# Layer 0 attention: q and k projected once per four heads, laid out through memory, the next batch's projections placed in the pooling stage

**Trace summary.** How to read it: one execution, slowest core, us unless ns; L and a number is a source line. 1 busy time by engine, 2 the same in 40 slices (tenths; PEclk the granted TensorE clock), 3 DMA queues, 4 the chain that set the end, 5 groups by cost and what they waited for, 6 DMA issues and landing times. The chain is left out here.

```text
span 1669.2 us, 22724 instructions
## 1 busy us (share of the span) xinstructions
PE 1411.0 (85%) x7732; PEld 711.3 (43%) x7732; DVE 985.4 (59%) x1662; ACT 797.4 (48%) x1142; POOL 469.6 (28%) x521
## 2 busy tenths in 40 slices
PE   5987987897866989999459888874999989989988
PEld 1334333334323456666225545541444444444433
DVE  4755856756535779989857777742434344444444
ACT  2823824724624898888414434331424434434443
POOL 1310710801703762222068999800000000000000
PEclk7997998988977999999769999997989999989999
DMA  7990020000003541111332212112100010010000
GB/s 251 286 83 1 22 95 0 25 0 0 27 0 92 168 152 46 55 54 34 107 115 87 73 40 70 41 25 75 73 1 1 0 63 0 0 64 1 0 13 13
DMA packets 84430, 94.06 MB, mean 56 GB/s; under 512 B 33334, under 2 KB 67782, under 8 KB 82806
## 3 DMA queue, kind: packets, MB, share of 16 engines
q1 hardware_dynamic: 75942, 75.70, 17.8%
q0 software_dynamic: 5328, 15.62, 2.7%
q10 hardware_dynamic: 3072, 1.58, 0.4%
HBM read 57.06 MB, written 29.45 MB: 52 GB/s over the span
## 5 line engine op out<-in xcount | busy, mean ns | idle before, releaser
L2644 DVE SCALAR_TENSOR_TENSOR c_h_lo<-ps,c_h_hi 128x512 f16<-128x512 f32 x96 | 65.9, 690 | 149.0 <-ACT c_h_hi L2530 148.9
L1400 DVE TENSOR_SCALAR_CACHE_REDUCE below<-mag_w,trial 128x2048 bf16<-128x2048 f32 x62 | 145.3, 2344 | 1.6 <-DVE trial L1392 0.2
L2044 DVE TENSOR_REDUCE l_mx<-ps 128x1 f32<-128x128 f32 (+3 forms) x256 | 112.6, 484 | 55.0 <-PE ps L1798 54.1
L1323 ACT ACTIVATE rows<-mag_w,trial 128x2048 bf16<-128x2048 f32 x62 | 124.3, 2006 | 34.2 <-DVE trial L1392 31.6
L2530 ACT ACTIVATE c_h_hi<-ps 128x512 f16<-128x512 f32 x96 | 57.1, 596 | 151.5 <-PE ps L2365 151.5
L1939 ACT ACTIVATE l_prob<-ps 128x1280 f32<-128x1280 f32 x64 | 79.2, 1237 | 97.6 <-PE ps L1821 86.7
L878 POOL TENSOR_TENSOR prob<-prob,causal 128x256 f32<-128x256 f32 x64 | 52.1, 815 | 224.7 <-DVE prob L722 223.2
L2363 PE MATMUL ps<-c_h_hi,net_hi 128*128 128x512 f16 x256 | 101.7, 397 | 9.1 <-DVE c_h_lo L2719 6.0
L2364 PE MATMUL ps<-c_h_lo,net_hi 128*128 128x512 f16 x256 | 101.5, 396 | 0.0
L2365 PE MATMUL ps<-c_h_hi,net_lo 128*128 128x512 f16 x256 | 101.0, 395 | 0.0
L2715 DVE TENSOR_TENSOR c_h_f<-gelu,p_b 128x512 f32<-128x512 f32 x64 | 44.2, 692 | 89.8 <-ACT gelu L2571 89.8
(11 more groups left out here) (428 smaller groups left out, 3723.4 us busy)
## 6 DMA issues: line engine op xcount, KB each, us to landing
slots<-rows SPq DMA_DIRECT2D x1, 17280.0 KB, 66.9
w_first<-in_experts SPq DMA_DIRECT2D x48, 256.0 KB, 3.4
x_row<-slots SPq DMA_DIRECT2D x39, 128.5 KB
w_hi<-routed_out SPq DMA_DIRECT2D x8, 512.0 KB, 8.3
l_spread<-rec_d SPq DMA_DIRECT2D x16, 256.0 KB, 5.1
type_stage<-in_type_wi SPq DMA_DIRECT2D x4, 1024.0 KB, 5.0
type_stage<-in_type_wo SPq DMA_DIRECT2D x4, 1024.0 KB, 7.0
prob<-in_l_up SPq DMA_DIRECT2D x1, 2304.0 KB, 8.6
```

The source lines that it names most:

```text
L1323: act.activation(marks, mag[2][:, :], ACT.Sign, bias=trial[:, 2 + i:3 + i].bitcast(F32), scale=-1.0, accum_out=count[:, 2 + i:3 + i]).then ...
L1400: dve.tensor_scalar(below[:, :], values[:, :], limit, 0.0, ALU.is_lt, ALU.add, accum_out=into).then_inc(counted, 1)
L2044: dve.tensor_reduce(mx[:, p % 2, qt, a:a + 1], ps[:, tile % 3, 0:qt * P + P], AX, ALU.max).then_inc(row_max, 1)
L2644: dve.scalar_tensor_tensor(h_lo[:, q % 4, :], ps[:, q % 4, :], 0.0, h_hi[:, q % 4, :], ALU.max, ALU.subtract).then_inc(h_lo_done, 1)
```

**Old kernel.**

| what | us |
|---|---|
| time, median of 3 runs | 1670.78 |
| profiled execution: its own time / its span | 1671.48 / 1669.2 |
| PE, ACT, DVE, POOL busy over the span | 1411.0, 797.4, 985.4, 469.6 |
| batch 0: first exponential of a head starts / last one starts | 51.78 / 91.01 |
| batch 1: the same | 168.25 / 210.97 |
| batch 2: the same | 287.14 / 331.42 |
| batch 3: the same | 407.24 / 451.03 |
| one exponential (ACT L584), one clip (DVE L722) | 1.24, 0.95 |
| one mask multiplication on GpSimd (POOL L878 or L880), one send (POOL L892) | 0.82, 1.18 |
| one DVE multiplication of 128x256 float32 (L785) | 0.42 |
| transfer that fills the rows with zeros: 17280 KB | 66.9 |

**Computes.**

```python
c_q = x @ W_DQ                      # 256 -> 64
Qc = (c_q @ W_UQ).reshape(B, S, N_HEADS, D_H).transpose(0, 2, 1, 3)
Qr = rope((c_q @ W_QR).reshape(B, S, N_HEADS, D_HR).transpose(0, 2, 1, 3))
c_kv = x @ W_DKV
Kc = (c_kv @ W_UK).reshape(B, S, N_HEADS, D_H).transpose(0, 2, 1, 3)
Kr = rope((x @ W_KR)[:, None, :, :])           # one for all heads
V = (c_kv @ W_UV).reshape(B, S, N_HEADS, D_H).transpose(0, 2, 1, 3)
scores = jnp.clip(jnp.einsum('bhqd,bhkd->bhqk', Q, K), -80.0, 80.0)
scores = jnp.where(causal, scores, -jnp.inf)
weights = jax.nn.softmax(scores / sqrt(24), axis=-1)
out = einsum('bhqk,bhkd->bhqd', weights, V) ... @ W_O
```

**Patch.** The up-projections of q and k are packed so that 128 output rows hold four heads of 32 rows; `project` runs four times per batch and not sixteen, all into PSUM banks 6 and 7. ScalarE and VectorE leave a high and a low part in `compact`, which is written to a tensor in memory and read back by eight transfers per group of four heads as the padded stacks. The four projections of the next batch stand between the steps of pooling and routing; those of batch 0 stand before its heads. One of the two mask multiplications moves from GpSimd to VectorE. The zero fill of the rows is split in two, a quarter early and the rest after batch 0's stacks, from another source tile, and only GpSimd waits for it. The packed weights are 1536 columns wide and not 4608, `sel_rope_q` 512 and not 2048.

```diff
-    q_hi = sb("q_hi", [P, 2, S], F16)
-    k_hi = sb("k_hi", [P, 2, S], F16)
-    q_st = sb("q_st", [P, 2, S], F16)
-    k_st = sb("k_st", [P, 2, S], F16)
+    compact = sb("compact", [P, 2, 2, 2, S], F16)
+    q_st = sb("q_st", [P, 2, 4, S], F16)
+    k_st = sb("k_st", [P, 2, 4, S], F16)
+    clean = mag[0][:, 0:D].bitcast(F16)[:, None, :]
...
+    stacks_d = nc.dram_tensor("stacks_d", (2, H * 32, 2, S), F16, kind="Internal").ap()
...
+        CLEAR_AT = (0, SLOT_TILES // 4, SLOT_TILES)
+
+        def clear_slots(n):
+
+            tiles = slice(CLEAR_AT[n], CLEAR_AT[n + 1])
+            sp.dma_start(slots[tiles, :, 0:2 * D].rearrange("i p n -> p i n"),
+                         clean[:, :, :].to_broadcast([P, tiles.stop - tiles.start, 2 * D])).then_inc(slots_clear, 16)
+
+        def write_compact(b, c):
+
+            sp.wait_ge(qk_done, b * 2 * NG + 2 * c + 2)
+            if not (type(b) is int and b == 0):
+                sp.wait_ge(stack_in[c % 2], (2 * b - 1 + c // 2) * 128)
+            for i in range(2):
+                sp.dma_start(stacks_d[i, c * P:c * P + P, :, :], compact[:, c % 2, i, :, :]).then_inc(compact_out[c % 2], 16)
+
+        def read_stacks(b, g):
+
+            sp.wait_ge(compact_out[g % 2], (2 * b + g // 2 + 1) * 32)
+            if g >= 2:
+                sp.wait_ge(pe_s, b * H + 4 * (g - 2) + 4)
+            elif not (type(b) is int and b == 0):
+                sp.wait_ge(pe_s, b * H)
+            for i, (st, parts) in enumerate(((q_st, (0, 0, 1, 1)), (k_st, (0, 1, 0, 1)))):
+                for n, part in enumerate(parts):
+                    sp.dma_start(st[32 * n:32 * n + 32, g % 2, :, :],
+                                 stacks_d[i, g * P:g * P + P, part, :].rearrange("(h r) s -> r h s", h=4)).then_inc(stack_in[g % 2], 16)
+
+        def stacks(b):
+
+            write_compact(b, 0)
+            read_stacks(b, 0)
+            write_compact(b, 1)
+            read_stacks(b, 1)
+            write_compact(b, 2)
+            write_compact(b, 3)
+            read_stacks(b, 2)
+            read_stacks(b, 3)
+
+        sp.wait_ge(v_clear, 5)
+        clear_slots(0)
         sp.wait_ge(norm_done, DC)
         load_adapter(1)
-        sp.wait_ge(v_clear, 4)
+        stacks(0)
+        clear_slots(1)
         sp.wait_ge(consts_in, ALL_CONSTS)
-        sp.dma_start(slots[:, :, 0:2 * D].rearrange("i p n -> p i n"),
-                     rows[:, 0:1, 0:2 * D].to_broadcast([P, SLOT_TILES, 2 * D])).then_inc(slots_clear, 16)
         sp.dma_start(slots[:, :, 2 * D:ROW].bitcast(U32).rearrange("i p n -> p i n"),
                      spare_row[:, :, None], allow_slow_non_contiguous=True).then_inc(slots_clear, 16)
-        with sp.Fori(2, B) as b:
-            sp.wait_ge(norm_done, b * DC)
-            load_adapter(b)
+        for b in range(1, B - 1):
+            sp.wait_ge(norm_done, (b + 1) * DC)
+            load_adapter(b + 1)
+            stacks(b)
+        stacks(B - 1)
...
-        def project(b, h):
-
-            bank = 2 * (h % 2)
-            if h >= 2:
-                pe.wait_ge(qk_done, b * 2 * H + 2 * (h - 2) + 2)
-            pe.matmul(ps[:, bank, :], w_up_hi[:, UQ + h * P:UQ + h * P + P], cq[:, :], start=True, stop=False)
-            pe.matmul(ps[:, bank, :], w_up_lo[:, UQ + h * P:UQ + h * P + P], cq[:, :], start=False, stop=False)
-            pe.matmul(ps[:, bank, :], sel_rope_q[:, h, :], qr_hi[:, :], start=False, stop=False)
-            pe.matmul(ps[:, bank, :], sel_rope_q[:, h, :], qr_lo[:, :], start=False, stop=True).then_inc(pe_q, 1)
-            pe.matmul(ps[:, bank + 1, :], w_up_hi[:, UK + h * P:UK + h * P + P], ck[:, :], start=True, stop=False)
-            pe.matmul(ps[:, bank + 1, :], w_up_lo[:, UK + h * P:UK + h * P + P], ck[:, :], start=False, stop=False)
-            pe.matmul(ps[:, bank + 1, :], sel_rope_k[:, :], kr[:, :], start=False, stop=True).then_inc(pe_k, 1)
+        def project(b, c):
+
+            if c == 0:
+                pe.wait_ge(kr_done, b + 1)
+                pe.wait_ge(qr_hi_done, b + 1)
+                pe.wait_ge(qr_lo_done, b + 1)
+                pe.wait_ge(v_done, b * 2 + 2)
+            else:
+                pe.wait_ge(qk_done, b * 2 * NG + 2 * c)
+            at = c * P
+            pe.matmul(ps[:, 6, :], w_up_hi[:, UQ + at:UQ + at + P], cq[:, :], start=True, stop=False)
+            pe.matmul(ps[:, 6, :], w_up_lo[:, UQ + at:UQ + at + P], cq[:, :], start=False, stop=False)
+            pe.matmul(ps[:, 6, :], sel_rope_q[:, c, :], qr_hi[:, :], start=False, stop=False)
+            pe.matmul(ps[:, 6, :], sel_rope_q[:, c, :], qr_lo[:, :], start=False, stop=True).then_inc(pe_q, 1)
+            pe.matmul(ps[:, 7, :], w_up_hi[:, UK + at:UK + at + P], ck[:, :], start=True, stop=False)
+            pe.matmul(ps[:, 7, :], w_up_lo[:, UK + at:UK + at + P], ck[:, :], start=False, stop=False)
+            pe.matmul(ps[:, 7, :], sel_rope_k[:, :], kr[:, :], start=False, stop=True).then_inc(pe_q, 1)
 
         def scores(b, h):
 
-            pe.wait_ge(qk_done, b * 2 * H + 2 * h + 2)
+            g = h // 4
+            if h % 4 == 0:
+                pe.wait_ge(stack_in[g % 2], (2 * b + g // 2 + 1) * 128)
             if h >= 1:
                 pe.wait_ge(exp_done, b * H + h)
             for kt in range(NT):
                 n = S - kt * P
-                mm = pe.matmul(sc_ps[:, S_AT[kt]:S_AT[kt] + n], k_st[:, h % 2, kt * P:kt * P + P],
-                               q_st[:, h % 2, kt * P:S], start=True, stop=True)
+                mm = pe.matmul(sc_ps[:, S_AT[kt]:S_AT[kt] + n], k_st[:, g % 2, h % 4, kt * P:kt * P + P],
+                               q_st[:, g % 2, h % 4, kt * P:S], start=True, stop=True)
...
+            pe.wait_ge(masked_low, b * H + 4 * g + 4)
...
-        def begin_heads(b):
-            pe.wait_ge(kr_done, b + 1)
-            pe.wait_ge(qr_hi_done, b + 1)
-            pe.wait_ge(qr_lo_done, b + 1)
-            pe.wait_ge(v_done, b * 2 + 2)
-            project(b, 0)
-            project(b, 1)
-
         def heads(b):
             for h in range(H):
-                if 1 <= h < H - 1:
-                    project(b, h + 1)
...
-        begin_heads(0)
+        for c in range(NG):
+            project(0, c)
+        pe.wait_ge(qk_done, 2 * NG)
...
-            pool(b)
-            pe.wait_ge(v_done, (b + 1) * 2 + 2)
+            turn_shares(b)
+            project(b + 1, 0)
+            pool(b, 0)
+            project(b + 1, 1)
+            pool(b, 1)
+            project(b + 1, 2)
             route(b)
+            project(b + 1, 3)
+            pe.wait_ge(qk_done, (b + 2) * 2 * NG)
             token_rows(b)
-            pe.wait_ge(rt, b * RT + 1)
-            begin_heads(b + 1)
...
-        def high_parts(b, h):
-            act.wait_ge(pe_q, b * H + h + 1)
-            act.activation(q_hi[:, h % 2, :], ps[:, 2 * (h % 2), :], ACT.Copy).then_inc(qk_hi, 1)
-            act.wait_ge(pe_k, b * H + h + 1)
-            act.activation(k_hi[:, h % 2, :], ps[:, 2 * (h % 2) + 1, :], ACT.Copy).then_inc(qk_hi, 1)
+        def high_parts(b, c):
+            if not (type(b) is int and b == 0 and c < 2):
+                act.wait_ge(compact_out[c % 2], (2 * b + c // 2) * 32)
+            for i in range(2):
+                act.wait_ge(pe_q, b * 2 * NG + 2 * c + i + 1)
+                act.activation(compact[:, c % 2, i, 0, :], ps[:, 6 + i, :], ACT.Copy).then_inc(qk_hi, 1)
...
-                if h + 1 < H:
-                    high_parts(b, h + 1)
...
+                if ahead:
+                    high_parts(b + 1, m)
...
-            act.wait_ge(slots_clear, 32)
+            pool_keep(b, True)
+            high_parts(b + 1, 2)
+            high_parts(b + 1, 3)
             keep_rows(b)
             route(b)
-            high_parts(b + 1, 0)
...
-        def split_stacks(b, h):
-            dve.wait_ge(qk_hi, b * 2 * H + 2 * h + 1)
-            if h >= 2:
-                dve.wait_ge(pe_s, b * H + h - 1)
-            dve.scalar_tensor_tensor(q_st[:, h % 2, :], q_hi[:, h % 2, :], signs[:, 0:1], ps[:, 2 * (h % 2), :],
-                                     ALU.mult, ALU.add).then_inc(qk_done, 1)
-            dve.wait_ge(qk_hi, b * 2 * H + 2 * h + 2)
-            dve.scalar_tensor_tensor(k_st[:, h % 2, :], k_hi[:, h % 2, :], signs[:, 2:3], ps[:, 2 * (h % 2) + 1, :],
-                                     ALU.mult, ALU.add).then_inc(qk_done, 1)
+        def low_parts(b, c):
+            if not (type(b) is int and b == 0 and c < 2):
+                dve.wait_ge(compact_out[c % 2], (2 * b + c // 2) * 32)
+            for i in range(2):
+                dve.wait_ge(qk_hi, b * 2 * NG + 2 * c + i + 1)
+                dve.tensor_tensor(compact[:, c % 2, i, 1, :], ps[:, 6 + i, :], compact[:, c % 2, i, 0, :], ALU.subtract).then_inc(qk_done, 1)
+
+        def mask_last(b, h):
+
+            dve.wait_ge(clipped, b * H + h + 1)
+            pair = prob[:, h % PSLOT, S_AT[3]:S_AT[3] + 2 * P].rearrange("p (t q) -> p t q", t=2)
```

(85 more changed lines are left out.)

**After the run.** Slower: a run takes 1.3% more time than it did.

The changed kernel takes 1694.73 us (median of 4 runs, 1687.09 to 1700.93) against 1670.97 us before: the ratio is 1.0134, with a 95% interval of 1.0092 to 1.0176. It is slower by 24 us.

The account below looks back on a forecast made before the run. ScalarE was taken to set the pace in the heads. A gain of 21 us there against losses of 11 us at the start and 12 us in the pooling stages gave +2 us: 1673 us, between 1657 and 1698.

Parts of the forecast that it names:

- a head's loop of 2.05 us: Heads, no weighing before: exponential, scores, exponential on ScalarE was to take 1.24 plus 0.81 us of wait, 2.05 us.
- the gain of 21 us: Heads: fifteen steps a batch were to take 37 us, against 39.2, 42.7, 44.3 and 43.8 us; gain about 21 us.
- The rival that was named: Heads: less TensorE work lowers its granted clock, some 7 us a batch, 1700 us; slower by over 0.5% had 0.38.
- GpSimd with one mask keeps up: Heads of the later three batches: two masks and a send (2.8 us) outlast a head; with one mask GpSimd keeps up.
- The step with a weighing: Heads: 4.1 us expected after a weighing, as VectorE's new 0.42 us mask stands behind the next head's clip.
- 11 us lost at the start: Batch 0's projections in the open: its first exponential was to move from 51.8 to about 63 us, 11 us lost.
- 12 us lost between the batches: Three pooling stages: projections and last copies add about 5.5 us, less 1.5 us no longer beginning the heads; 12 us lost.
- Transfers fit behind the work: Transfers throughout the kernel: they were to fit behind the work, with no term in the sum.

**Why the prediction was right on its range and wrong in its central sum.**

The forecast was 1673 us, hardly a change, from a gain of 21 us in the heads and losses of 11 us at the start and 12 us between the batches. Measured were 1694.73 us, inside the range of 1657 to 1698 us but 3 us from its upper end, and the range reached so far for a rival that the sum left out. Slower by over 0.5%, which came, had a chance of 0.38, hardly more than the 0.37 of no change.

**The step that failed: a head's loop of 2.05 us, and with it the gain of 21 us** (the forecast's own terms, four times 36.9 us against 170.0, give 22.4). The forecast took 1.24 us of exponential and 0.81 us of wait for the scores from a row in which TensorE had its full clock. The change takes away 12 of 16 projections of a batch and the others leave the heads, so TensorE is busy for 26 of 43 us there and not 37 of 39. The granted clock fell from 1.00 (batch 0) to 0.69, the four scores matmuls of a head took 1.25 us and not 0.72 in six to nine of a batch's 16 heads, the weighings 3.2 to 4.5 us and not 2.36, and a step from one exponential to the next came to 2.58 us in over half of the steps without a weighing. From first to last exponential the four batches took 42.7, 41.5, 42.7 and 43.4 us, in sum 170.3 us against 170.0 before. Of the 22.7 us over what the forecast's steps add up to, 14.9 lie in the steps without a weighing and 7.8 in the twelve with one. **This is the main cause of the outcome: the heads gained nothing, and the price of the projections outside them remained.** With five extra matmuls of 512 columns after each head that no weighing follows, the grant came back to 0.96, the heads to 36.6 us in every batch and the kernel to 1671.31 us (ratio to the kernel before 0.998, interval 0.996 to 1.0001). With five matmuls of 16 columns in the same places the grant was 0.69 to 0.72 and the kernel took 1691.35 us, so it is not the number of instructions that brings it back.

**The rival that was named is what happened.** The forecast gave the fall of the grant as the strongest way to end slower, at about 7 us a batch and 1700 us. It came to 4.8 to 6.9 us a batch over the 36.6 us of the full clock. The error was to leave this case out of the sum, although the profile before showed a grant of 0.77 in a pooling stage. The Trainium skill, "TensorE: Matmul & The Clock Gate", section "Part 1: The HAM clock gate", says that the slow clock is the default and that activity lifts it; the run with the extra matmuls agrees (0.69 to 0.96).

**GpSimd with one mask keeps up: right.** Before, the heads of batches 1 to 3, in which it also sends rows, took 3.5 to 5.1 us longer than those of batch 0. At the full clock, with the extra matmuls, they all take 36.6 us, the same as batch 0; no run put the second mask back alone. The step with a weighing was put at 4.1 us; with the extra matmuls it is 3.5 to 3.7, as the weighing itself takes 2.36 us and waits only 0.6 to 0.7 us for VectorE's mask. In the changed kernel such steps took 3.9 to 5.5 us.

**11 us lost at the start: right in size.** The first exponential moved from 51.78 to 62.60 us, 10.8 us later. The four projections of batch 0 follow one another in two PSUM banks, 3.2 to 4.6 us apart, and ScalarE's last copies waited 3.8 us for a buffer to be written out, which the forecast had held possible. It had put the later ones 3.2 us apart; from the second to the third it was 4.56 us, with the second's matmuls 0.43 us apart, at the low clock. No run changed this part alone; the size is read from the trace.

**12 us lost between the batches: right in kind, too large.** The stretches grew by 2.5, 2.3 and 3.6 us, 8.4 in all. Without projections and copies there, and without the stacks' transfers, they were 73.8 us, 6.0 us less than with the projections (the forecast had 5.5, less 1.5 for those that no longer begin the heads), and 2.6 us less than in the kernel before (76.4), which began the heads with two projections in the open.

**Transfers fit behind the work: right for the heads.** Without the writes and reads of the stacks of batches 1 to 3 the kernel took 1689.73 us and the heads were as long (41.3 to 42.6 us). It missed one place: in the run with the extra matmuls ScalarE waited 7.0 us once, since the writes stand in SyncE's queue behind the zero fill's 4-byte pieces, which held it for 44 us, and a small load behind them for another 32 us. In the changed kernel no such wait shows between the batches.

The terms as measured, up to the last exponential of layer 0: 10.8 + 8.4 + 0.3 = 19.5 us. The medians differ by 24 us, which leaves an estimated 4 us behind it, where the work is the same. Part of them is in the last batch's pooling: from the last exponential of the heads to ScalarE's last copy out of the pooling matmuls it takes 60.5 us and not 56.9, and 58.7 to 60.5 us in the four runs with a further change. In the changed kernel the pooling matmuls took 9.2 us and not 7.1, and the spreading of the sums 7.2 and not 5.3, as at a lower clock; no run set this apart.

**What to carry to other kernels.**

When work leaves a stage in which TensorE was nearly always busy, the durations of the matmuls that stay have to be taken from rows at the low clock as well: here a stage lost 95 of 252 TensorE matmuls, nearly all of them full ones of 512 columns, and gained nothing until needless matmuls of 1.2 us a head took their place. Work that was hidden behind another engine costs its full time where it is moved to, unless there is a wait there that it fills; price the new place first. And a transfer that a later stage needs should not stand in the program behind one of many tiny pieces on the same queue.

**What the runs showed of the hardware.**

The heads of the changed kernel ran at a grant of 0.65 to 0.72, with TensorE busy for 25 to 27 us of 41 to 43, although it never waited longer than 1.3 us at a time there (batches 0 and 1). With 60 matmuls of 512 columns more in a batch the grant was 0.96; with as many of 16 columns it was 0.69 to 0.72. One zero-fill transfer of 4-byte pieces (67.5 KB in all) held its issuing queue for 44 us, and the small load behind it for another 32 us, behind 13 MB that had been queued just before (the run with the extra matmuls; 41 and 26 us in the changed kernel). Clips on VectorE took 0.84 us on average and not 0.95 in the changed kernel, in which GpSimd has one mask of two to apply and the projections are out of the heads; no run parts the two.
